# A gated output weight made once per batch, and a reordered start, in an adaLN attention and expert kernel

## The edit

The output weight is loaded with its rows permuted (eight transfers of 16 rows), so that `val` is kept in the order (m h), in which the divisor and the numerator already stand, and is written densely. `wo_ga` for all batches is replaced by `w_o_ga` for one batch; its factor `ga_bc` is copied from PSUM by ScalarE in the start, and VectorE makes the product once per batch, when the last chunk of the batch before has been projected. The bias rows are loaded among the weights and under their semaphore, and are split after the first statistics and the conditioning. GpSimd makes all its constants before step 0 of its program. Step 2 of batch 0 is moved behind the weight transposes on TensorE and ScalarE, and the blocks of VectorE at step 3 are moved to step 2 in part.

```diff
-            for k, b_ in enumerate((bq, bk, bv)):
-                load(bias_row[0:1, ts(k, P)], b_.rearrange("(a n) -> a n", a=1), b_loaded)
             load(wmod_sb[:], wmod, c_loaded)
             load(x_batch(0), x_rows[0], x_loaded[0])
-            for k, w in enumerate((wq, wk, wv)):
+            for k, (w, b_) in enumerate(((wq, bq), (wk, bk), (wv, bv))):
                 load(w_qkv[:, ts(k, P)], w, w_loaded)
-            load(w_o[:], wo, w_loaded)
+                load(bias_row[0:1, ts(k, P)], b_.rearrange("(a n) -> a n", a=1), w_loaded)
+            for m in range(HD):
+                load(w_o[m * HEADS:(m + 1) * HEADS, :], wo.rearrange("(h m) n -> m h n", m=HD)[m], w_loaded)
...
-            nc.gpsimd.memset(ones_f[:], 1.0).then_inc(s["const_all"], 1)
-            step(0, 0)
-            step(0, 1)
-            step(0, 2)
             made(nc.gpsimd.memset(pick[:], -MASKED_OUT))
...
-            nc.gpsimd.memset(x_all[:, NCH * P:], 0.0).then_inc(s["const_late"], 1)
-
-            for c in range(3, CPB):
+            made(nc.gpsimd.memset(x_all[:, NCH * P:], 0.0))
+            nc.gpsimd.memset(ones_f[:], 1.0).then_inc(s["const_all"], 1)
+
+            for c in range(CPB):
                 step(0, c)
...
+                    pe.wait_ge(s["woga_done"], b5 + 1)
                     mm(ps_q[:, 256:384], ones_b[:], gabo_parts[:, ts(b5, D)], start=True, stop=False)
-                    mm(ps_q[:, 256:384], valT[:, c5 % 2, :], wo_ga[:, ts(b5, D)], start=False, stop=False)
+                    mm(ps_q[:, 256:384], valT[:, c5 % 2, :], w_o_ga[:], start=False, stop=False)
...
             step(0, 0)
-            pe.wait_ge(w_loaded, 80)
+            pe.wait_ge(w_loaded, 128 + 16 * (HD - 1))
             pe.wait_ge(s["dve_const"], 1)
             pe.wait_ge(s["setup_dve"], 9)
             step(0, 1)
-            step(0, 2)
...
             last.then_inc(s["setup_pe"], 1)
+            step(0, 2)
             pe.wait_ge(s["setup_act"], 5)
             pe.wait_ge(s["setup_dve"], 16)
-            pe.wait_ge(s["woga_done"], 2)
...
             A(g_raw[:], ps_q[0:B, 0:D], ACT.Copy).then_inc(s["setup_act"], 1)
+            act.wait_ge(s["setup_dve"], 10)
...
             xn1(0, 0)
-            act.wait_ge(s["setup_dve"], 10)
-            for c in range(3):
-                step(0, c)
+            step(0, 0)
+            step(0, 1)
             act.wait_ge(s["setup_pe"], 4)
...
+            A(dw[:, 0:UNITS - 1, :].rearrange("p u d -> p (u d)"), ps_c[2][:], ACT.Copy)
+            act.wait_ge(s["setup_pe"], 5)
+            A(ga_bc[:, 0:512], ps_q[:], ACT.Copy)
+            A(ga_bc[:, 512:1024], ps_s[:], ACT.Copy).then_inc(s["setup_act"], 1)
+            for c in range(2, CPB):
                 step(0, c)
...
-                    V.tensor_tensor(val[:, c4 % 2, :].rearrange("p (h m) -> p m h", m=HD), num[:, 0:HD, :],
+                    V.tensor_tensor(val[:, c4 % 2, :].rearrange("p (m h) -> p m h", m=HD), num[:, 0:HD, :],
                                     rec.rearrange("p (o h) -> p o h", o=1).broadcast_to([P, HD, HEADS]),
                                     ALU.mult).then_inc(s["norm_done"], 1)
+
+                def next_w_o_ga():
+
+                    if valid(m) and c5 == CPB - 1 and (is_reg or b < B):
+                        dve.wait_ge(s["y_done"], m + 1)
+                        V.tensor_tensor(w_o_ga[:], w_o[:], ga_bc[:, ts(b, D)], ALU.mult).then_inc(s["woga_done"], 1)
...
                 sum_over_d()
+                next_w_o_ga()
...
-            dve.wait_ge(b_loaded, 48)
-            V.tensor_scalar(bias_row[0:1, 0:2 * P], bias_row[0:1, 0:2 * P], 1.0, None, ALU.add)\
-                .then_inc(s["setup_dve"], 1)
-            dve.wait_ge(s["dve_const"], 2)
-            dve.wait_ge(s["setup_dve"], 1)
-            split_row(dve, lambda k: bias_parts[32 * k:32 * k + 1, 0:3 * P], bias_row, 1, 3 * P, s["setup_dve"], 1)
...
             dve.wait_ge(x_loaded[0], 16)
             statistics((0, 1), (ts(0, P), ts(1, P)))
             dve.wait_ge(s["stat_done"], 2)
             mean_var(0, 0, 2)
+
+            dve.wait_ge(s["setup_act"], 1)
+            V.tensor_scalar(condT[:, 0, :], condT[:, 0, :], 1.0, None, ALU.add).then_inc(s["setup_dve"], 1)
...
+            dve.wait_ge(w_loaded, 128 + 16 * (HD - 1))
+            V.tensor_scalar(bias_row[0:1, 0:2 * P], bias_row[0:1, 0:2 * P], 1.0, None, ALU.add)\
+                .then_inc(s["setup_dve"], 1)
+            dve.wait_ge(s["setup_dve"], 4)
+            split_row(dve, lambda k: bias_parts[32 * k:32 * k + 1, 0:3 * P], bias_row, 1, 3 * P, s["setup_dve"], 4)
 
             dve.wait_ge(s["setup_act"], 2)
             V.tensor_scalar(modT[:, 1, :], modT[:, 1, :], 1.0, None, ALU.add)
...
-                if c == 3:
+                if c == 2:
 
                     dve.wait_ge(s["setup_dve"], 14)
                     V.tensor_tensor(gabo[:], g8[:], bo_8[:], ALU.mult).then_inc(s["setup_dve"], 1)
...
-                    dve.wait_ge(s["setup_pe"], 5)
-                    for half, bank_ in enumerate((ps_q, ps_s)):
-                        V.tensor_tensor(wo_ga[:, ts(half, 512)].rearrange("p (b d) -> p b d", d=D),
-                                        bank_[:].rearrange("p (b d) -> p b d", d=D),
-                                        w_o[:].rearrange("p (o d) -> p o d", o=1).broadcast_to([P, 4, D]),
-                                        ALU.mult).then_inc(s["woga_done"], 1)
+                if c == 3:
+                    dve.wait_ge(s["const_all"], 1)
                     V.tensor_tensor(dw_lo[:, UNITS - 1, :], dw[:, UNITS - 1, :], dw_hi[:, UNITS - 1, :].bitcast(F32),
                                     ALU.subtract).then_inc(s["dwlo_done"], 1)
+                    dve.wait_ge(s["setup_act"], 5)
+                    V.tensor_tensor(w_o_ga[:], w_o[:], ga_bc[:, 0:D], ALU.mult).then_inc(s["woga_done"], 1)
                 if c == 6:
-                    dve.wait_ge(s["const_late"], 1)
                     dve.wait_ge(x_loaded[1], 16)
                 step(0, c)
```

More of the change, by code:

```diff
@@ L116, in adaln_block @@
         w_o = sa("w_o", [P, P])
+        w_o_ga = sa("w_o_ga", [P, P])
         cond_sb = sa("cond_sb", [B, D])
@@ L122, in adaln_block @@
         mod2 = sa("mod2", [P, 2])
-        wo_ga = sa("wo_ga", [P, B * D])
+        ga_bc = sa("ga_bc", [P, B * D])
         g_raw = sa("g_raw", [B, D])
@@ L194, in adaln_block @@
         c_loaded = sem("c_loaded")
-        b_loaded = sem("b_loaded")
         w_loaded = sem("w_loaded")
@@ L198, in adaln_block @@
         out_stored = sem("out_stored")
-        names = """const_ident const_all const_late dve_const gabo_split setup_pe setup_act setup_dve
+        names = """const_ident const_all dve_const gabo_split setup_pe setup_act setup_dve
             xn_done xnT_done hT_done qkv_done v_done exp_done elu_done kv_done C_done qm_done red_done
@@ L450, in _ @@
             nc.tensor.transpose(ps_t[:, 0:B], cond_sb[:], ident[0:B, 0:B]).then_inc(s["setup_pe"], 1)
-            pe.wait_ge(s["setup_dve"], 9)
+            pe.wait_ge(s["setup_dve"], 3)
             for k in (0, 1, 3, 4, 5):
@@ L603, in _ @@
                 step(B, c)
-            pe.wait_ge(s["const_late"], 1)
             pe.wait_ge(s["qm_done"], 3 * NCH)
@@ L837, in _ @@
             A(rwT[:], ps_i[:, 384:384 + E], ACT.Copy).then_inc(s["setup_act"], 1)
-            A(dw[:, 0:UNITS - 1, :].rearrange("p u d -> p (u d)"), ps_c[2][:], ACT.Copy).then_inc(s["setup_act"], 1)
-            for c in range(3, CPB):
+            A(dw[:, 0:UNITS - 1, :].rearrange("p u d -> p (u d)"), ps_c[2][:], ACT.Copy)
[3 more added lines that the diff above has]
+            for c in range(2, CPB):
                 step(0, c)
@@ L1045, in _ @@
             mean_var(0, 0, 2)
+            dve.wait_ge(s["setup_act"], 1)
+            V.tensor_scalar(condT[:, 0, :], condT[:, 0, :], 1.0, None, ALU.add).then_inc(s["setup_dve"], 1)
+            dve.wait_ge(s["setup_dve"], 1)
+            V.reciprocal(condT[:, 1, :], condT[:, 0, :]).then_inc(s["setup_dve"], 1)
+            dve.wait_ge(s["setup_dve"], 2)
+            V.tensor_tensor(condT[:, 2, :], ps_t[:, 0:B], condT[:, 1, :], ALU.mult).then_inc(s["setup_dve"], 1)
+            dve.wait_ge(w_loaded, 128 + 16 * (HD - 1))
[3 more added lines that the diff above has]
+            split_row(dve, lambda k: bias_parts[32 * k:32 * k + 1, 0:3 * P], bias_row, 1, 3 * P, s["setup_dve"], 4)
             dve.wait_ge(s["setup_act"], 2)
```

## The computation

```python
mod = (silu(c) @ wmod).reshape(8, 6, 1, -1)
sa, ca, ga, sb, cb, gb = (mod[:, i] for i in range(6))
ga = (2 * (ga >= 0) - 1) * maximum(abs(ga), 0.25)
h = layernorm(x) * (1 + ca) + sa
v = (h @ Wv + bv).reshape(B, S, H, hd)
q, k = elu(h @ Wq + bq) + 1.0, elu(h @ Wk + bk) + 1.0
# per step: s += k (x) v; z += k; values = (q . s) / (q . z + 1e-6)
x = x + ga * (values @ Wo + bo)
# then the second norm, and x + gb * (experts(h) + shared(h))
```

## The kernel as it stood

| what | value |
|---|---|
| median of three runs | 545.17 us (544.54 to 545.95) |
| the profiled execution, its own time | 545.95 us |
| its span in the profile | 544.2 us |
| granted TensorE clock, mean | 0.971 |
| PE / DVE / ACT / POOL busy | 508.5 / 425.6 / 355.8 / 241.2 us |

### Its profile

One profiled execution on the slowest core, in us unless ns is written; L12 is line 12 of the kernel. 1 busy time (PEld: TensorE's weight loads), 2 busy tenths in 40 slices (PEclk: granted clock), 3 DMA queues, 4 the chain that ended last, 5 costly groups with the idle time before them and its releaser, 6 DMA issues.

```text
span 544.2 us, 11997 instructions
## 1 busy us (share of the span) xinstructions
PE 508.5 (93%) x2639; PEld 382.2 (70%) x2655; DVE 425.6 (78%) x1055; ACT 355.8 (65%) x993; POOL 241.2 (44%) x349
## 2 busy tenths in 40 slices
PE   3699999999999999999999966699999999999996
PEld 2467777777777777777777744477777777777774
DVE  6679998998989989989899997756666666656664
ACT  2346787777877877877878755256656565555653
POOL 3556787788777877887778842000000000000000
PEclk9889999999999999999999975899999999999999
DMA  7900010101010010011100111001000000100001
GB/s 203 228 1 1 2 40 39 39 0 39 39 39 0 39 39 38 0 39 39 39 0 39 41 39 40 0 12 29 20 19 19 19 19 19 39 19 19 19 20 39
DMA packets 24888, 18.65 MB, mean 34 GB/s; under 512 B 2315, under 2 KB 20646, under 8 KB 24870
## 3 DMA queue, kind: packets, MB, share of 16 engines
q1 hardware_dynamic: 24870, 18.44, 10.9%
HBM read 5.85 MB, written 4.19 MB: 18 GB/s over the span
## 4 chain that ended last, share of the span: by engine, by line
PE 79%; issue 6%; POOL 6%; ACT 4%; DVE 3%; POOLq 0%; ACTq 0%; DVEq 0%
PE ps_c L507 16%; PE ps_a L467 7%; POOL kv L381 3%; PE ps_i L565 2%; PE ps_q L529 2%; PE ps_a L466 2%; PE ps_q L618 2%; PE ps_i L618 2%; PE ps_c L510 2%; PE ps_s L648 2%; PE ps_s L517 2%; PE ps_q L530 2%; PE ps_c L648 2%; PE ps_q L619 2%; PE ps_t L618 2%
## 5 line engine op out<-in xcount | busy, mean ns | idle before, releaser
L507 PE MATMUL ps_c<-kv,tri 128*128 128x384 f32 (+1 forms) x384 | 128.7, 456 | 0.0
L381 POOL TENSOR_TENSOR kv<-qk,v_aug 128x1024 f32<-128x1024 f32 x64 | 126.0, 1969 | 0.0
L962 DVE TENSOR_TENSOR prod<-ps_c,qk 128x384 f32<-128x384 f32 x192 | 99.1, 544 | 1.3 <-PE ps_c L507 1.0
L1205 DVE TENSOR_TENSOR hid_lo<-hid,hid_hi 128x512 fp32r<-128x512 f32 x78 | 54.1, 693 | 44.7 <-ACT hid_hi L866 43.6
L507 PEld LDWEIGHTS ps_c<-kv,tri 128*128 128x128 f32 x384 | 64.4, 193 | 30.5 <-issue 12.0
L1005 DVE TENSOR_REDUCE red<-prod 128x144 f32<-128x1152 f32 x64 | 85.3, 1332 | 0.0
L866 ACT ACTIVATE hid_hi<-hid 128x512 fp32r<-128x512 f32 x80 | 50.7, 633 | 48.2 <-DVE hid L1191 45.1
L467 PE MATMUL ps_a<-w_qkv,hT 128*128 128x384 f32 x128 | 53.7, 502 | 0.0
L954 DVE SCALAR_TENSOR_TENSOR qk<-e_qk,ps_a 128x256 f32<-128x256 f32 x64 | 27.0, 421 | 30.0 <-ACT e_qk L759 24.6
L1191 DVE TENSOR_TENSOR hid<-silu_g,ps_i 128x512 f32<-128x512 f32 x40 | 27.5, 688 | 18.4 <-PE ps_i L620 17.6
L756 ACT ACTIVATE v_aug<-ps_a 128x128 f32<-128x128 f32 x64 | 25.0, 391 | 23.8 <-PE ps_a L467 22.7
(11 more groups left out here) (226 smaller groups left out, 1321.0 us busy)
## 6 DMA issues: line engine op xcount, KB each, us to landing
x_all<-in_L_attn_x_dram SPq DMA_DIRECT2D x8, 512.0 KB, 7.1
h_hi<-hi_w SPq DMA_DIRECT2D x16, 256.0 KB, 2.3
h_lo<-lo_w SPq DMA_DIRECT2D x16, 256.0 KB, 2.4
out_dram<-x_all SPq DMA_DIRECT2D x16, 256.0 KB, 2.3
wmod_sb<-in_L_wmod_dram SPq DMA_DIRECT2D x1, 384.0 KB
raw_g<-L_ffn_expert_gate_w_dram SPq DMA_DIRECT2D x1, 256.0 KB
raw_u<-n_L_ffn_expert_up_w_dram SPq DMA_DIRECT2D x1, 256.0 KB
raw_d<-L_ffn_expert_down_w_dram SPq DMA_DIRECT2D x1, 256.0 KB
```

Of the source, the lines that this page charges most:

```text
L381: nc.gpsimd.tensor_tensor(kv[:, c2 % 2, :].rearrange("p (m h d) -> p m h d", h=HEADS, m=HD), k_b.broadcast_to(shape), v_b.broadcast_to(shape),
L507: last = mm(ps_c[k][:, 0:w], tri[:], kv[:, c3 % 2, k * BANKW:k * BANKW + w], start=True, stop=True)
L962: V.tensor_tensor(prod[:, cols].rearrange("p (m x) -> p m x", x=P), ps_c[k][:, 0:BANKW].rearrange("p (m x) -> p m x", x=P), qk[:, c3 % 4, ...
L1205: V.tensor_tensor(hid_lo[:, j % 2, :], hid[:, j % 2, :], hid_hi[:, j % 2, :].bitcast(F32), ALU.subtract).then_inc(s["lo_done"], 1)
```

## Expected

TensorE was taken to set the pace in attention; start gain and cost cancel, draining steps give some 0.3 us, a high clock up to 2 us at under half. Forecast 544.2 us, range 541.8 to 546.8.

## On the chip

New time over old: 1.0078, so slower.

The changed kernel takes 548.29 us as the median of 7 runs (547.78 to 551.94), against 545.10 us (544.41 to 546.11) for the kernel before, run beside it. The ratio is 1.0078, with a 95% interval of 1.0049 to 1.0106: slower by 0.8%. The profiled execution is a further one and took 551.5 us, like the three longer ones of the seven (550.16 to 551.94).

A forecast was written before the change was run, and what follows sets the result against it.

The forecast's parts named there:

- weight transposes: TensorE's transposes of weights in the start; forecast to still begin near 17.6 us, with one early step moved behind them.
- step 3: Step of the start behind the moved early step; forecast at about 26.0 us against 26.12 before, gain and cost cancelling.
- the new product of each batch: One 128x128 product per batch added on VectorE in the attention stage; forecast at about 0.28 us, off the path.
- off the path: Forecast for the attention stage's two small VectorE changes, where TensorE sets the pace: busy 34.64 of 35.00 us, VectorE 31.84.
- Dense `val`: VectorE's strided write of `val` in the attention stage made dense; forecast from 0.38 to about 0.28 us, 64 times.
- The start: The part ahead of the loop, forecast to decide the outcome; first hT about 3 us later, step 3 nearly unchanged.
- The last transfer ahead of the bias split: Last landing under the w_loaded wait in the start; forecast at about 9 to 10 us, after seven more transfers.
- the split: VectorE's splitting of the biases in the start, now behind the w_loaded wait; forecast to take about 3.4 us.
- The first hT: First hT made in the start; forecast at some 14 to 15 us against 11.45 before, about 3 us later.
- one way to end slower: Late bias split holds back the first qkv; weight transposes 2 us late or at low clock; about 547 us. Slower: 0.16.
- The clock ahead of step 3: If TensorE's clock stays up through the start, step 3 is up to 2 us shorter; chance a little under half.
- The idle time of TensorE ahead of step 3: TensorE's gap in the start; forecast to fall from 3.1 to about 1.6 us with the moved step in it.

## Afterwards

### Why the prediction was wrong

The forecast was 544.2 us, with 0.48 on no change and 0.36 on faster. The kernel became slower, 548.29 us against 545.10, a ratio of 1.0078 (1.0049 to 1.0106), outside the range of 541.8 to 546.8 us.

**The step that failed: the new product of each batch was put at 0.28 us of VectorE and called off the path.** It takes 1.51 us each of the seven times in the loop. This is the main cause of the outcome. The product reads both inputs from SBUF and comes 0.60 us after the start of GpSimd's `kv` product of 1.97 us; it ends 0.14 us after `kv` does. VectorE is 1.2 us late from there, `val` and the second norm's `xn` of the next step are late, and TensorE, which sets the pace, waits 0.6 us for the first and up to 0.5 us for the second each time. A batch takes 37.27 us instead of 36.50. With the same product moved to the next step, where `kv` is just ending, it took 0.28 us, a batch 36.39 us, and the kernel 545.05 us (ratio 0.9986, 0.9974 to 0.9999). An operation of one SBUF input put in its place, beside the same `kv` (a reduction, so that `ga` is left out), took 0.28 us, a batch again 36.39 us, and the kernel 544.32 us (ratio 0.9981, 0.9966 to 0.9997). The collision so costs 37.27 - 36.39 = 0.88 us a batch, 6.2 us over seven. Against the kernel before, the loop is longer by 7 x 0.77 = 5.4 us in the traces. The medians differ by 3.2 us only; likely the clock of the start makes part of the runs shorter (below), but that is not shown.

The Trainium skill states this rule in "SBUF — State Buffer": by the section "Who interferes with whom" a VectorE instruction with two SBUF inputs contends with a GpSimd instruction that reads SBUF, and by "Summary: rules for kernel authors" the second one to issue is blocked until the first has finished. The trace agrees: 1.51 us against 0.28 us for the same product, while `kv` keeps its 1.97 us. The section "Who interferes with whom" also says that a `tensor_reduce` never contends on this chip; the reduction beside `kv` took 0.28 us.

**The evidence was there.** In the trace of the kernel before, a cast of 8x128 in the start is recorded with 1.90 us, beside a `kv` of 1.96 us, where its like took 0.34 and 0.71 us. And in the loop `kv` already starts 0.60 us ahead of the place between the reduction and the statistics into which the product was put:

```profile
20.30 1.96 POOL L381 TENSOR_TENSOR kv<-qk,v_aug 128x1024 f32<-128x1024 f32 x1
20.43 1.90 DVE L217 CAST hop<-gabo_p 8x128 f32<-8x128 bf16 x1
...
71.65 0.38 DVE L996 TENSOR_TENSOR val<-nd,ps_c 128x128 f32<-128x128 f32 x1
...
71.86 1.33 DVE L1005 TENSOR_REDUCE red<-prod 128x144 f32<-128x1152 f32 x1
...
72.51 1.97 POOL L381 TENSOR_TENSOR kv<-qk,v_aug 128x1024 f32<-128x1024 f32 x1
73.11 0.86 DVE L933 BATCH_NORM_STATS2 st<-x_all 128x6 f32 x4
```

The forecast took the duration of a 128x128 operation from a moment in which GpSimd did nothing, and never asked what GpSimd does where the product is put.

**Dense `val`: right, and worth less than its record says.** It was forecast to fall from 0.38 to 0.28 us off the path. It fell to 0.27 us, but the reduction behind it overlapped the longer record: it starts 0.21 us after `val` before and 0.19 us after it now, so VectorE gains 0.02 us each time. With the products put back into the start a batch took 36.49 us, against 36.50 before, though `val` was dense.

**The start: right in its direction, too small in its size.** The last transfer ahead of the bias split was put at 9 to 10 us; the split began at 9.57. (The forecast counts seven more transfers in the wait; it is ten, three of them the bias rows, and seven more in the queue.) But the split was taken to last 3.4 us, and lasts from 9.57 to 14.70 us, 5.1 us, since GpSimd now makes its constants beside it (one subtraction of 1x384 takes 1.32 us instead of 0.55). The first hT came at 16.54 us, not 14 to 15, the weight transposes began at 19.04, not 17.6, and step 3 at 27.20 us, not 26.0. With the eight transfers of the output weight taken out of the wait, the split lay ahead of the largest of these constants and took 3.7 us, and all of this came 3.5 us earlier. The forecast named one way to end slower: weight transposes 2 us late, and about 547 us. They were 1.4 us late, but this is the smaller part. With the products put back into the start and the reordered start kept, the kernel took 546.57 us against 545.35, a ratio of 1.0017 (1.0001 to 1.0033). That the named 547 us lies near the measured 548.29 is luck, since most of the loss came from the loop.

**The clock ahead of step 3: held open, and open it was.** The idle time of TensorE ahead of step 3 was put at 1.6 us and was 1.59. The forecast gave a little under half to a high clock in step 3, worth up to 2 us. In the profiled execution of the changed kernel it was low (0.50 between 26 and 30 us, the lower of the two levels, 1.2 GHz). In the kernel with the one-input operation, whose start is the same code, it was high (1.00, 2.4 GHz), and from step 3 to step 4 passed 4.00 us (26.98 to 30.98) instead of 6.67 (27.20 to 33.87): 2.67 us, more than the forecast allowed.

### What to carry to other kernels

Ask of every VectorE operation with two inputs in SBUF what GpSimd does at that moment, and price it by the rest of GpSimd's instruction (here 1.37 us of `kv` were left, and the product took 1.51), not by its own duration elsewhere. Look in the profile for one operation with two very different durations; where GpSimd is busy in the long ones, move the operation into a gap of GpSimd or bring one input from PSUM: the `prod` operations here, with one input from PSUM, took the same 0.5 us each with `kv` running beside them (two in 1.01 us) as without it. For this product the input from PSUM inside the loop was not tried. A small product taken out of a start and into a loop is paid once per turn, at the price of the place where it lands.

### What the runs showed of the hardware

- The blocked operation is shown as busy, not as waiting: 1.51 us of `w_o_ga` and 1.88 us of `dw_lo`, where the same operation takes 0.28 us alone. Both end 0.14 to 0.16 us after `kv`. No idle time is recorded ahead of them, so no wait points at GpSimd. The seven products alone put 7 x 1.23 = 8.6 us of waiting into VectorE's busy time. What runs right behind `val` shows the reverse: its record fell by 0.106 us with the dense write, and the next instruction starts 0.02 us sooner.
- A cast with one SBUF input was also held: 1.87 us for 8x128 beside `kv` in the changed kernel, 0.21 us for its like just before it. The statistics (0.86 us for four) and the reductions (1.35 us), with one SBUF input as well, kept their times beside `kv`. Why the cast was held and they were not, no run here tried.
- After nearly the same idle time of TensorE, 1.59 and 1.57 us, and with the same code, the granted clock between 26 and 30 us was 0.50 in one execution and 1.00 in another; with the moved product, after 2.01 us of idle time, it was 0.69. In the changed kernel TensorE had been busy until 25.6 us; the clock was 1.00 up to 25.5 us, 0.50 in every half microsecond from 26.0 to 32.5 us, and 1.00 again from 33.0 us, after TensorE had been at work since 27.20 us. These windows are of the changed kernel, of the one with the one-input operation and of the one with the moved product, in this order:

```profile
26.00:30.00 4.00, 2.80 (x6) 1.76 (x7) 3.40 (x8) 1.99 (x7) 1.96 (x1) 0.50 0.41 100
```

```profile
26.00:30.00 4.00, 3.02 (x14) 2.15 (x15) 3.75 (x11) 1.80 (x7) 2.20 (x3) 1.00 0.40 100
```

```profile
26.00:30.00 4.00, 3.12 (x7) 1.73 (x8) 3.69 (x9) 1.71 (x6) 2.30 (x3) 0.69 0.41 102
```

- The seven runs of the changed kernel fall into 547.8 to 548.3 us, with a mean clock of 0.979 to 0.982, and 550.2 to 551.9 us, with 0.973 to 0.977. The clock of the start would account for about 2.7 us of that; which runs had it high was seen only in the profiled ones, so this stays likely and not shown.
- With the output weight of the batch at a fixed address a batch takes 36.39 us, with one at an address made from the batch number 36.49 to 36.50. What makes these 0.1 us was not tried by itself.
